# Group 0 of a gated low-rank product: token rows as weights and A moved, tile by tile, in an eight-core attention and adapter kernel

**Trace summary.** How to read it: one execution, slowest core, us unless ns; L and a number is a source line. 1 busy time by engine, 2 the same in 40 slices (tenths; PEclk the granted TensorE clock), 3 DMA queues, 4 the chain that set the end, 5 groups by cost and what they waited for, 6 DMA issues and landing times.

```text
span 47.5 us, 1202 instructions; the slowest of 8 cores (46.6 to 47.5 us)
## 1 busy us (share of the span) xinstructions
PE 43.0 (91%) x335; PEld 37.2 (78%) x335; DVE 29.3 (62%) x105; ACT 27.5 (58%) x78; POOL 19.2 (41%) x30
## 2 busy tenths in 40 slices
PE   0999999799996999899999999999999999999800
PEld 0997888497782565689999999999888889999600
DVE  0803563996895775995879994999998206030120
ACT  0093160899999997599999999699940000000000
POOL 2300120043939396091689999105996000000000
PEclk9999999999999999999999999999888999999999
DMA  0089579999999999830000000000000000412003
GB/s 0 11 270 186 72 177 194 325 341 351 352 328 341 328 317 338 328 131 0 0 0 0 0 0 14 0 0 0 7 0 7 0 14 0 154 66 94 16 2 109
DMA packets 3031, 5.79 MB, mean 122 GB/s; under 512 B 336, under 2 KB 1872, under 8 KB 3024
## 3 DMA queue, kind: packets, MB, share of 16 engines
q1 hardware_dynamic: 2592, 5.31, 36.4%
q10 hardware_dynamic: 432, 0.39, 2.7%
HBM read 5.18 MB, written 0.52 MB: 120 GB/s over the span
## 4 chain that ended last, share of the span: by engine, by line
PE 68%; DMA 14%; DVE 6%; issue 3%; SPq 3%; DVEq 0%
DMA vs_sb<-vs 14%; PE bank L867 8%; PE bank L729 8%; PE bank L727 8%; PE bank L728 8%; PE bank L881 8%; PE bank L872 8%; PE bank L810 5%; PE bank L761 2%; PE bank L837 2%; PE bank L773 2%; PE bank L819 2%; DVE prob_t L543 2%; DVE minus_max L525 1%; PE bank L734 1%
## 5 line engine op out<-in xcount | busy, mean ns | idle before, releaser
L727 PE MATMUL bank<-b_hi,hgt_hi 128*128 128x256 f32 (+1 forms) x24 | 7.8, 325 | 0.0
L729 PE MATMUL bank<-b_hi,hgt_lo 128*128 128x256 f32 (+1 forms) x24 | 7.8, 324 | 0.0
L728 PE MATMUL bank<-b_lo,hgt_hi 128*128 128x256 f32 (+1 forms) x24 | 7.8, 324 | 0.0
L906 PE MATMUL bank<-const-bfloat16-1.0 128*128 128x128 bf16 x67 | 6.7, 270 | 1.1 <-PEq L36 1.1
L906 PEld LDWEIGHTS bank<-const-bfloat16-1.0 128*128 128x128 bf16 x67 | 5.7, 125 | 1.5 <-issue 1.2
L362 ACT ACTIVATE prob<-bank,minus_max 128x128 f32<-128x128 f32 x16 | 5.2, 406 | 1.3 <-DVE minus_max L525 1.3
L656 DVE TENSOR_TENSOR result<-bank,signed_x 128x256 f32<-128x256 f32 x4 | 1.6, 422 | 6.7 <-PE bank L729 6.7
L303 POOL TENSOR_TENSOR a_lo<-a_raw,a_hi 128x512 fp32r<-128x512 f32 x4 | 5.1, 1298 | 0.0
L728 PEld LDWEIGHTS bank<-b_lo,hgt_hi 128*128 128x128 f32 x24 | 4.7, 196 | 0.4
L727 PEld LDWEIGHTS bank<-b_hi,hgt_hi 128*128 128x128 f32 x24 | 4.7, 195 | 0.4
L729 PEld LDWEIGHTS bank<-b_hi,hgt_lo 128*128 128x128 f32 x24 | 4.7, 194 | 0.3
(11 more groups left out here) (103 smaller groups left out, 85.4 us busy)
## 6 DMA issues: line engine op xcount, KB each, us to landing
b_raw<-b SPq DMA_DIRECT2D x4, 512.0 KB, 11.8
a_raw<-a SPq DMA_DIRECT2D x3, 512.0 KB, 9.0
a_raw<-a SPq DMA_DIRECT2D x2, 256.0 KB, 7.7
out<-result SPq DMA_DIRECT2D x4, 128.0 KB, 1.7
x_sb<-x ACTq DMA_DIRECT2D x3, 128.0 KB, 3.2
vs_sb<-vs SPq DMA_DIRECT2D x1, 129.0 KB, 6.7
qkc_sb<-qkc SPq DMA_DIRECT2D x1, 128.0 KB, 2.8
x_sb<-x SPq DMA_DIRECT2D x1, 128.0 KB, 6.0
```

What stands on the lines that cost most here:

```text
L727: nc.tensor.matmul(dst, hi_l, hi_r, start=start, stop=False)
L728: nc.tensor.matmul(dst, hi_l, lo_r, start=False, stop=False)
L729: return nc.tensor.matmul(dst, lo_l, hi_r, start=False, stop=stop)
L906: nc.tensor.matmul(unused[:, 0:P], ones, ones, start=True, stop=True)
```

**Starting point.**

| | before |
|---|---|
| time, median of 2 runs | 49.11 us (48.93 to 49.3) |
| time of the profiled execution | 49.1 us |
| span of its slowest core (5) in the profile | 47.5 us |
| spans of the eight cores | 46.6 to 47.5 us |
| granted TensorE clock, mean by core | 0.983 to 1.0 |
| TensorE busy (PE) | 43.0 us, 91% |
| VectorE / ScalarE / GpSimd busy | 29.3 / 27.5 / 19.2 us |

**Task.**

```python
x = x + tanh(g_xattn[0]) * xattn(layernorm(x), ctx, Wq, Wk, Wv, Wskip)
xf = layernorm(x)                                  # 2048 rows of 512 in all, 256 on a core
scores = xf @ Wr.T                                 # 64 experts
top_vals, top_idx = top_k(scores, 16)
G = zeros; G[row, top_idx] = softmax(top_vals)
h = einsum('nd,krd->nkr', xf, A)                   # 64 x 16 = 1024 hidden columns
out = einsum('nkr,kdr->nd', h * G[:, :, None], B)
x = x + tanh(g_ffn[0]) * out * 2
```

**Change tried.** Group 0 of `h` is now made with the token rows of `xft` as weights and A's 256 columns moved, for each tile by itself (`hidden_tokens`), so that it comes out with tokens on partitions. VectorE multiplies it by the gates as they are (`multiply_tokens`), TensorE turns the product back into the same bank (`turn_hidden`, four transposes), and the split into high and low goes on from there. The products of group 0 stand among the turns of `xf` and replace seven fillers; the scores' and the gates' turns have other places in TensorE's list. In the opening some instructions on ScalarE, VectorE and TensorE change places.

```diff
 # TensorE
+            def hidden_tokens(t, part, chunks):
+                own = slice(t * P, (t + 1) * P)
+                for c in chunks:
...
+                    w = nc.tensor.matmul(ps_h[0][:, t * 2 * P:(t + 1) * 2 * P], (xft_lo if part == 1 else xft_hi)[:, c, own],
+                                         (a_lo if part == 2 else a_hi)[:, 0, c], start=t == 0 and part == 0 and c == 0,
+                                         stop=t == 1 and part == 1 and c == CHUNKS - 1)
+                if t == 1 and part == 1 and chunks[-1] == CHUNKS - 1:
+                    w.then_inc(h_tok_made, 1)
+            def turn_hidden():
+                for n in range(2):
+                    for t in range(TILES):
+                        if n == 0:
+                            pe.wait_ge(hg_tok_made[t], 1)
+                        if n == 0 and t == 0:
+                            pe.wait_ge(hg_tok_made[1], 1)
+                        w = nc.tensor.transpose(ps_h[0][:, (n * TILES + t) * P:(n * TILES + t + 1) * P], hg_tok[t][:, n * P:(n + 1) * P], ident[:])
+                w.then_inc(hg_tok_turned, 1)
...
+            keep_busy(6, bank[7])
             value(0)
             value(1)
-            keep_busy(6, bank[7])
             skip(0, 0)
             skip(0, 1)
...
             turn_xf(0, 0)
             turn_xf(0, 1)
-            keep_busy(7, bank[3])
+            hidden_tokens(0, 0, (0, 1))
             turn_xf(1, 0)
             turn_xf(1, 1)
+            hidden_tokens(0, 2, (0, 1))
+            hidden_tokens(0, 0, (2, 3))
             turn_xf(1, 2)
-            for g in range(GROUPS):
+            hidden_tokens(0, 1, (0, 1))
+            hidden_tokens(1, 0, (0, 1))
+            hidden_tokens(1, 2, (0, 1))
+            hidden_tokens(0, 1, (2, 3))
+            hidden_tokens(1, 0, (2, 3))
+            score()
+            hidden_tokens(0, 2, (2, 3))
+            hidden_tokens(1, 2, (2, 3))
+            hidden_tokens(1, 1, (0, 1, 2, 3))
+            for n in range(2):
+                hidden(1, n, 0)
+            turn_scores()
+            for g in range(1, GROUPS):
                 for part in range(3):
-                    if (g, part) == (0, 0):
-                        for p, c in ((0, 0), (0, 1), (2, 0), (0, 2), (0, 3)):
-                            for n in range(2):
-                                hidden(0, n, p, [c])
-                    elif (g, part) == (0, 2):
-                        for n in range(2):
-                            hidden(0, n, 2, range(1, CHUNKS))
-                    else:
-                        for n in range(2):
+                    for n in range(2):
+                        if (g, part) != (1, 0):
                             hidden(g, n, part)
-                    if (g, part) == (0, 0):
-                        score()
-                    if (g, part) == (0, 1):
-                        turn_scores()
-                    if (g, part) == (2, 0):
+                    if (g, part) == (2, 1):
                         turn_gates()
+                    if (g, part) == (2, 2):
+                        turn_hidden()
 # VectorE
+            def multiply_tokens(t):
+                if t == 0:
+                    dve.wait_ge(h_tok_made, 1)
+                dve.wait_ge(gates_made[t], 1)
+                nc.vector.tensor_tensor(hg_tok[t][:].rearrange("p (n m) -> p n m", m=P),
+                                        ps_h[0][:, t * 2 * P:(t + 1) * 2 * P].rearrange("p (n m) -> p n m", m=P),
+                                        gates[t][:].rearrange("p r k -> p (r k)").unsqueeze(1).to_broadcast([P, 2, P]),
+                                        ALU.mult).then_inc(hg_tok_made[t], 1)
...
             largest(0, 0)
+            largest(0, 1)
             statistics(1)
-            largest(0, 1)
             mean(1)
             largest(0, 2)
-            reciprocals(0, 0)
             largest(0, 3)
             normalize(1, slice(0, P))
             normalize(1, slice(P, N))
+            reciprocals(0, 0)
             reciprocals(0, 1)
             reciprocals(0, 2)
+            largest(1, 0)
             reciprocals(0, 3)
-            largest(1, 0)
...
             low_b_first(0)
-            multiply(0)
+            multiply_tokens(0)
+            multiply_tokens(1)
             multiply(1)
 # ScalarE
             exps(0, 3)
+            divide_by_act()
             copy_v()
-            divide_by_act()
...
             high_a0(0)
+            high_wr()
             high_a0(1)
-            high_wr()
...
+            square(0)
             split_a(1)
-            square(0)
             square(1)
```

More of the change, by code:

```diff
@@ L135, in build_program @@
     gates_t = sb("gates_t", [P, TOK])
+    hg_tok = per_tile("hg_tok", [P, 2 * P])
     hgt_hi = sb("hgt_hi", [P, KR_CHUNKS, TOK], F32R, WEIGHT_OFFSET)
@@ L206, in build_program @@
     gates_turned = sem("gates_turned")
+    h_tok_made = sem("h_tok_made")
+    hg_tok_turned = sem("hg_tok_turned")
     h_made = sem("h_made")
@@ L246, in build_program @@
     b_copied = sem("b_copied")
+    hg_tok_made = sems("hg_tok_made")
     hg_made = sem("hg_made")
@@ L440, in high_hg @@
             def high_hg(g):
-                act.wait_ge(hg_made, g + 1)
+                if g == 0:
+                    act.wait_ge(hg_tok_turned, 1)
+                else:
+                    act.wait_ge(hg_made, g)
                 nc.scalar.activation(hgt_hi[:, 2 * g:2 * g + 2].rearrange("p j n -> p (j n)"), ps_h[g][:], ACT.Copy).then_inc(hgt_hi_made, 1)
@@ L626, in make_gates @@
                                             ALU.mult, ALU.mult).then_inc(gates_made[t], 1)
+            def multiply_tokens(t):
[6 more added lines that the diff above has]
+                                        ALU.mult).then_inc(hg_tok_made[t], 1)
             def multiply(g):
-                dve.wait_ge(h_made, g + 1)
+                dve.wait_ge(h_made, g)
                 dve.wait_ge(gates_t_made, 1)
@@ L851, in turn_gates @@
                 w.then_inc(gates_turned, 1)
-            def hidden(g, n, part, chunks=range(CHUNKS)):
+            def hidden_tokens(t, part, chunks):
+                own = slice(t * P, (t + 1) * P)
+                for c in chunks:
+                    if part == 0:
+                        if c in (0, HALVES):
+                            pe.wait_ge(a0_hi_made, c // HALVES + 1)
+                        for n, parts in enumerate(xf_parts[t]):
+                            if c == parts[0]:
+                                pe.wait_ge(xft_hi_made[t], n + 1)
+                    if part == 1:
+                        for n, parts in enumerate(xf_parts[t]):
+                            if c == parts[0]:
+                                pe.wait_ge(xft_lo_made[t], n + 1)
+                    if part == 2 and c in (0, HALVES):
+                        pe.wait_ge(a_lo_made, c // HALVES + 1)
+                    w = nc.tensor.matmul(ps_h[0][:, t * 2 * P:(t + 1) * 2 * P], (xft_lo if part == 1 else xft_hi)[:, c, own],
[3 more added lines that the diff above has]
+                    w.then_inc(h_tok_made, 1)
@@ L856, in hidden @@
+            def hidden(g, n, part):
                 dst = ps_h[g][:, n * TOK:(n + 1) * TOK]
                 own = slice(n * P, (n + 1) * P)
-                first = n == 0 and chunks[0] == 0
                 if part == 0:
-                    if first and g == 0:
-                        pe.wait_ge(a0_hi_made, 2)
-                    elif first:
+                    if n == 0:
                         pe.wait_ge(a_hi_made, g)
-                    for c in chunks:
-                        if n == 0 and g == 0:
-                            wait_for_chunk(xft_hi_made, c)
+                    for c in range(CHUNKS):
@@ L867, in hidden @@
                         nc.tensor.matmul(dst, a_hi[:, g, c, own], xft_hi[:, c], start=n == 0 and c == 0, stop=False)
                 if part == 1:
-                    for c in chunks:
-                        if n == 0 and g == 0:
-                            wait_for_chunk(xft_lo_made, c)
+                    for c in range(CHUNKS):
                         nc.tensor.matmul(dst, a_hi[:, g, c, own], xft_lo[:, c], start=False, stop=False)
                 if part == 2:
-                    if n == 0 and g == 0:
-                        pe.wait_ge(a_lo_made, chunks[-1] // HALVES + 1)
-                    elif n == 0 and g == 1:
+                    if n == 0 and g == 1:
@@ L879, in hidden @@
                         pe.wait_ge(a_lo_made, 2 * g)
-                    for c in chunks:
+                    for c in range(CHUNKS):
                         w = nc.tensor.matmul(dst, a_lo[:, g, c, own], xft_hi[:, c], start=False, stop=n == 1 and c == CHUNKS - 1)
-                    if n == 1 and chunks[-1] == CHUNKS - 1:
+                    if n == 1:
                         w.then_inc(h_made, 1)
```

**Predicted.** TensorE was taken to bound the kernel from the turning of xf to the last projection. Terms -0.65, -0.1, +0.49, +0.4 and +0.1 summed to about +0.25 us, giving 49.35 us, between 48.6 and 50.0 us.

**After the run.** Slower: a run takes 1.8% more time than it did.

The change made the kernel slower: the ratio of its time to the time before is 1.0178, with a 95% interval of 1.0142 to 1.0215, or about 0.88 us of 49.2. The medians of all runs are 50.39 us (12 runs, 49.85 to 51.77) against 49.22 us (10 runs, 48.92 to 50.37).

What follows compares the result with a forecast made beforehand.

Steps and rivals of the forecast that it cites:

- work done earlier, fillers gone: TensorE up to the end of the score products: six more products of group 0 done in place of fillers, about -0.65 us.
- opening: Opening: six fillers hidden behind the wait for vs, given 0.1 us of gain; its whole 0.35 us only in the faster case.
- four transposes: TensorE: four new 128x128 transposes turning group 0 back, priced at 0.49 us by those of 18.57.
- wait at the gates' turn: TensorE reaches the gates' turn at 28.8 us, gates finished on VectorE about 29.2 us: a wait of 0.4 us.
- wait for the gated tokens: Turn of group 0, ready at 30.5 us, waits for VectorE's multiplications by token ending near 30.6 us: another 0.1 us.
- The lead: TensorE by the end of the score products: six more products of group 0 done, about 0.65 us.
- That the projections have slack: Projections: their inputs have slack, so the whole sum of about +0.25 us is passed on to them.

**Why the prediction missed its time.**

The prediction saw the right mechanism and added its terms too low: it said +0.25 us, 49.35 us in all and at most 50.0; the ratio of 1.0178 is about +0.88 us, and the runs of the changed kernel behind this ratio took 49.85 to 50.23 us. The main cause of the outcome is that TensorE's own list now turns the scores behind sixteen products of A's groups where eight stood before, so that VectorE makes the gates 1.17 us later and TensorE waits 0.77 us at their turn. With the scores turned eight products earlier and all the rest of the change kept, the stage from the first turn of `xf` to the first projection went from 15.65 to 15.18 us (median core); with A's split put back ahead of the squares on ScalarE as well, it went to 14.75 us, 14.77 before the change, and the ratio to 1.0036 (0.9955 to 1.0118).

On core 2 the terms stand against the forecast like this (the opening lies ahead of the stage):

| term | forecast | measured | from |
|---|---|---|---|
| work done earlier, fillers gone | -0.65 | -0.48 | eight products more (0.94) by the gates' turn, reached at 10.30 us of the stage instead of 9.84 |
| opening | -0.1 | 0 | the kernel before with the opening's changes alone: ratio 1.0019 (0.9981 to 1.0057) |
| four transposes | +0.49 | +0.49 | 0.41, and 0.08 that the eight products after them take more (1.02 for 0.94) |
| wait at the gates' turn | +0.4 | +0.77 | 0.91 from the end of the products ahead of the turn to the next product, 0.14 before |
| wait for the gated tokens | +0.1 | +0.11 | eight products and the wait behind them, 29.85 to 30.98 us; eight products in 1.02 before |
| sum | +0.25 | +0.89 | the stage, from 14.77 to 15.66 us |

The forecast terms add up to 0.24 us; of the 0.65 us that are missing, 0.37 lies in the wait at the gates' turn, 0.17 in the work done earlier and 0.1 in the opening.

- **The step that failed** is the size of the wait at the gates' turn, "would be reached at 28.8 us and wait 0.4 us"; it measured 0.77 us. The forecast made the gates 0.9 us later, for the eight products put ahead of the scores' turn, and carried less into the sum (28.39 and 0.9 make 29.29 us, not 29.2). They were 1.17 us later: 0.90 for those eight products, and 0.25 because the scores' products themselves start later, with six products and their waits among the turns of `xf` ahead of them. And the wait was counted to the end of the gates on VectorE, while TensorE's next product came 0.27 us after that end (29.58 to 29.85 us), the second tile's transpose still to be done.
- **The lead** that TensorE gains by work done earlier was put at 0.65 us, six products (0.70 us) for hardly any more time. The count was right, but the scores' first product came 0.25 us later than before. TensorE stood still until the first high part of `xf` was there (19.70 us, 0.41 us of recorded wait), and a pair of products right behind a transpose took 0.32 us (20.18 to 20.50) where later pairs took 0.24.
- **The opening** was forecast as a gain of 0.1 us, because six fillers would go into TensorE's wait for the transfer of `vs`; it gave none. In the trace before, that wait is recorded on core 5 alone (0.26 us). On core 2 the fillers only changed places: the next products, those of `skip`, wait for the weights `skip_w` of ScalarE in both orders and start 0.54 us after ScalarE begins them before (9.26 to 9.80 us) and 0.55 after (9.61 to 10.16). Nor do the first exponentials go by that transfer: on core 5 they start at 8.39 us, and `vs` lands at 9.18. From the first exponential to the first turn of `xf` core 2 took 9.90 us before (8.32 to 18.22) and 9.96 after (8.68 to 18.64).
- **The transposes** were priced at 0.49 us from four others of the kernel, and the total came out so, partly by luck: it is 0.41 us for the four themselves and 0.08 for the products behind them, which the forecast did not count. With each of the four issued twice, TensorE took 0.41 us more for them (0.82 us), and the stage 0.35 to 0.52 us more core by core. The Trainium skill, in "TensorE: Matmul & The Clock Gate", Part 4: PE-mode transpose, gives about 275 ns for one 128x128 transpose (bf16) in a kernel; the records of the four here, in fp32, show 272 to 300 ns, close to it as a duration. As they overlap, one of them takes 0.10 us of the engine.
- **That the projections have slack** held in the changed kernel, whose projections took no longer than before. It did not hold for a further delay: with the gates' turn and the turn of group 0 put eight products later and the scores left late, the wait vanished at the turn (14.7 us for the stage), and the projections waited about 0.3 us at two places for the low parts of gated groups. From the first projection to the end it took 14.7 us instead of 13.85 (median core), and the kernel took 50.08 us.

The products with token rows as weights cost what the others do: eight of them went by in 0.93 us (23.11 to 24.04 us in the trace), like 0.94 before.

**What to carry to other kernels.**

When an engine feeds a chain on another engine and needs its result back, work put ahead of the feeding instruction can delay the return by its full length (here 0.90 us for eight products), whereas work gained elsewhere only fills the engine up to that return. So place the feeder first, then fill the time of the chain. Here the turn of the scores was worth 0.48 us of the stage by its place in the list alone, and 0.9 us together with the place of A's split on ScalarE, with no instruction changed.

Moving the consumer back instead hid the wait and shifted it to the next consumer of the same chain: with the turns of the gates and of group 0 put eight products later, the stage lost its wait and the projections gained one. Here the wait was cured where its chain begins. The Trainium skill, in "Perfetto Trace Analysis", Optimization Strategy, says to find what a gap waits for and to have that start sooner or end faster; the run with the scores turned earlier, which took 0.48 us off the stage, bears it out.

**What the runs showed that was not expected.**

Taking one wait away laid the next one bare at once. With only the scores turned earlier, TensorE waited for the copy of the scores (24.10 us, 0.24 us of recorded wait), since VectorE had a low part of A in front of it that ScalarE's squares had pushed back. In the changed kernel this lateness had cost nothing: the copy ended at 24.28 us, and the scores' turn came at 24.95 in any case. And the recorded waits are less than the loss at a place: at the gates' turn of the changed kernel 0.30 us is recorded, but the distance from the end of the products before to the start of the next shows 0.91 us, 0.77 more than without a wait.
